# First phase by pairs of token tiles with centered weights and token-major statistics, and a 512-column second product in the experts

## The chip, the cores and the metric

The kernel runs on one core of a Trainium2 chip. The metric is device time in microseconds of one execution; the median of three runs before the change is 1815.59 us (1815.19 to 1815.98).

## The reference

The input is one map of 256 channels and 64 x 64 = 4096 positions ("tokens"). All numbers are float32.

- A layer norm over the 256 channels of each token, then a 1x1 convolution `w_qkv` to q, k and v (8 heads of 32 channels), l2-normalised q and k, `softmax(q k^T * temperature) v` over all 4096 x 4096 pairs, a projection `w_proj`, and the residual.
- A second layer norm over the channels, a gate that picks 2 of 8 experts for each token, and for each expert `gelu(x W1 + b1) W2 + b2` with 1024 hidden channels, weighted by the gate and added to the residual.

## The kernel before

Every float32 operand of a large product is split into a high and a low part of type fp32r (high = the value rounded, low = value minus high), and a product is the sum of three terms: high*high, high*low, low*high. There are three phases, each a block with its own instruction streams for the engines; a block ends when all of its streams have ended.

**First phase, `qkv_phase` (L54 to L470).** Tokens go by 8 blocks of 512 (`x_blk`, 512 KB, two buffers), each in 2 steps of 2 tiles of 128 tokens. For each block:

- TensorE makes the channel means with a matrix of ones (`means`, L227), VectorE subtracts them (`center`, L378), ScalarE copies the high part (`x_high`, L299) and squares (`square_x`, L305), VectorE makes the low part (`x_low`, L384), TensorE makes the variances (`variances`, L234), ScalarE and VectorE make `rstd`.
- For each step TensorE makes q and k (`qk`, L258: 12 products of 512 columns) and v (`v`, L267: 12 of 256 columns). ScalarE squares q and k (L320), VectorE sums them by head (`sums`, L417), ScalarE takes roots (L331), VectorE makes the factor by four small operations (L435 to L446) and multiplies (`normed`, L453, into `hat`). TensorE transposes `hat` (`turn`, L245) into `ps_turn`, ScalarE copies the high part (L311) and VectorE makes the low part (`low`, L407), both into `parts`.
- SyncE stores the `parts` of a block (`store`): for q and for k two stores of 512 KB to `qk_dram` (L185) and three copies of head 0's 32 rows, 64 KB each, into `q_rows` or `k_rows` (L188). Its stream is a loop, in order: wait for `cen_ready` of block b, load `x_blk` of block b + 2 (L194), `store` of block b, which waits for the `low` of that block's last step. In the streams of the computing engines that `low` stands in the first half of the next block.

Ahead of the loop SyncE waits for GpSimd's two memsets of `q_rows` and `k_rows` (L212, L214) and for `shift_rows`, and issues 16 small transfers of them (L173, L175). At the end it waits for all stores.

**Second phase, `attention` inside `back_phase`.** Head 0 is read from the first buffers of `k_rows` and `q_rows`; heads 1 to 7 are loaded from `qk_dram`. ScalarE's exponentials (L663) run through nearly the whole phase. After it come the projection, second norm, gate and the tables of tokens by expert.

**Third phase, `expert_phase` (L1232 to L1539).** 37 tiles of 256 gathered tokens, ordered by expert. For each tile TensorE makes the first product (L1414, 48 products of 256 columns), transposes the next tile's tokens (L1396) and makes the second product (L1426: 8 hidden groups x 2 halves of the tokens x 3 terms = 48 products of 256 columns, summed in one PSUM bank `ps_y`). VectorE adds the bias (`y_bias`, L1524) and multiplies by the gate weight (`y`, L1528); GpSimd gathers (L1346) and scatters (L1368) rows by indirect DMA. In the first tile of each expert, ScalarE and VectorE also split the next expert's weights (L1440, L1444, L1486, L1494).

Of the kernel before, what the change touches and what calls it, by code (L numbers as in the profile page):

```python
# [53 lines left out]
def qkv_phase(nc, x, w_qkv_t, temperature, qk_dram, shift_dram, v_sb, k_rows, q_rows):  # L54

    x_blocks = x.rearrange("(c p) t -> p c t", p=P)
    w_view = w_qkv_t.rearrange("(c p) o -> p c o", p=P)
    TS = TB // P
    STEP = 2
    Q = TS // STEP
# [4 lines left out]
    CHUNK_TERMS = [(c, parts) for c in range(CC) for parts in ((HIGH, HIGH), (HIGH, LOW), (LOW, HIGH))]  # L72
    ROW_PARTS = [(HIGH, LOW, HIGH), (HIGH, HIGH, LOW)]
    STORES = 2 * CC + 2 * len(ROW_PARTS[0])
    with ExitStack() as ctx:
        sb, ps, sem = allocators(nc, ctx)
        w_qkv = sb("w_qkv", [P, CC, 3 * C], F32)
# [11 lines left out]
        x_cen = sb("x_cen", [P, CC, TB], F32)  # L89
        x_parts = sb("x_parts", [P, 2, 2, CC, TB], F32R)  # L90
        x_sq = sb("x_sq", [P, CC, TB], F32)
        std = sb("std", [P, TS], F32)
        rstd = sb("rstd", [P, TS], F32)
        rstd_temp = sb("rstd_temp", [P, TS, NH], F32)
        sq = sb("sq", [P, STEP * QK], F32)
        sum_sq = sb("sum_sq", [P, STEP * NH], F32)
        root = sb("root", [P, STEP * NH], F32)
        norm = sb("norm", [P, STEP * NH], F32)
        guarded = sb("guarded", [P, STEP * NH], F32)
        rnorm = sb("rnorm", [P, STEP * NH], F32)  # L100
        factor = sb("factor", [P, STEP * NH], F32)
        hat = sb("hat", [P, Q, STEP, QK], F32)
        parts = sb("parts", [P, 2, 2, CC, 2, TB], F32R)
        ps_stat = ps("ps_stat", [P, TB], F32)
        ps_qk = ps("ps_qk", [P, Q, STEP, QK], F32)
        ps_v = ps("ps_v", [P, STEP, C], F32)
        ps_turn = ps("ps_turn", [P, 2, CC, ST], F32)
        w_loaded = sem("w_loaded")
        x_even_loaded = sem("x_even_loaded")
        x_odd_loaded = sem("x_odd_loaded")  # L110
        temp_loaded = sem("temp_loaded")
        consts_set = sem("consts_set")
# [5 lines left out]
        mean_ready = sem("mean_ready")  # L118
        w_high_ready = sem("w_high_ready")
        w_low_ready = sem("w_low_ready")  # L120
        cen_ready = sem("cen_ready")
        x_high_ready = sem("x_high_ready")
        x_low_ready = sem("x_low_ready")
        xsq_ready = sem("xsq_ready")
        var_ready = sem("var_ready")
        std_ready = sem("std_ready")
        rstd_ready = sem("rstd_ready")
        rstd_temp_ready = sem("rstd_temp_ready")
        qk_ready = sem("qk_ready")
        sq_ready = sem("sq_ready")  # L130
        sum_ready = sem("sum_ready")
        root_ready = sem("root_ready")
        norm_ready = sem("norm_ready")
        guard_ready = sem("guard_ready")
        rnorm_ready = sem("rnorm_ready")
        factor_ready = sem("factor_ready")
        hat_ready = sem("hat_ready")
        turned = sem("turned")
        high_ready = sem("high_ready")
        low_ready = sem("low_ready")  # L140
        v_ready = sem("v_ready")
        v_copied = sem("v_copied")
        even_stored = sem("even_stored")
        odd_stored = sem("odd_stored")
        ident = sb("ident0", [P, P], F32)
        block = ctx.enter_context(nc.Block())

        x_loaded = [x_even_loaded, x_odd_loaded]
        stored = [even_stored, odd_stored]

        def over_blocks(loop, project):
            project(0, 0, first=True)
            with loop(0, NB // 2 - 1) as i:
                project(i, 1)
                project(i + 1, 0)
            project(NB // 2 - 1, 1, last=True)

        @block.sync  # L160
        def _(sp):
            for buffer_stored in stored:
                sp.sem_inc(buffer_stored, START)
            sp.dma_start(x_blk[:, 0], x_blocks[:, :, 0:TB]).then_inc(x_loaded[0], DMA)
            sp.dma_start(w_qkv[:], w_view).then_inc(w_loaded, DMA)
            sp.dma_start(x_blk[:, 1], x_blocks[:, :, TB:2 * TB]).then_inc(x_loaded[1], DMA)
            sp.dma_start(temp_col[:], temperature).then_inc(temp_loaded, DMA)
            sp.dma_start(temp_row[:, 0:HEADS], temperature.rearrange("h a -> a h").to_broadcast([P, HEADS])
                         ).then_inc(temp_loaded, DMA)
            sp.wait_ge(shift_step, 4)  # L170
# [6 lines left out]

            def store(i, u):
                tokens = bass.ds((2 * i + u) * TB, TB)
                for kind, rows in enumerate((q_rows, k_rows)):  # L180

                    sp.wait_ge(low_ready, START + 2 * Q * (2 * i + u) + 2 * (Q - 1) + kind + 1)
                    for c in range(CC):
                        dst = qk_dram[kind, :, c * P:(c + 1) * P, tokens]
                        sp.dma_start(dst.rearrange("s p t -> p s t").bitcast(F32),  # L185
                                     parts[:, u, kind, c].bitcast(F32)).then_inc(stored[u], DMA)
                    for r, part in enumerate(ROW_PARTS[kind]):
                        sp.dma_start(rows[r * D:(r + 1) * D, 0, tokens].bitcast(F32),  # L188
                                     parts[0:D, u, kind, 0, part].bitcast(F32)).then_inc(stored[u], DMA)

            with sp.Fori(0, NB // 2 - 1) as i:
                for u in range(2):
                    sp.wait_ge(cen_ready, 2 * i + u + 1)
                    sp.dma_start(x_blk[:, u], x_blocks[:, :, bass.ds((2 * i + u + 2) * TB, TB)]  # L194
                                 ).then_inc(x_loaded[u], DMA)
                    store(i, u)
            for u in range(2):
                store(NB // 2 - 1, u)
            for buffer_stored in stored:
                sp.wait_ge(buffer_stored, START + DMA * STORES * NB // 2)  # L200
# [3 lines left out]
        @block.gpsimd  # L204
        def _(pool):
            nc.gpsimd.memset(ident[:], 0.0).then_inc(ident_set, 1)
# [4 lines left out]
            pool.wait_ge(ident_set, 2)  # L211
            nc.gpsimd.memset(q_rows[3 * D:, :].bitcast(F32), 0.0).then_inc(rows_set, 1)  # L212
            pool.wait_ge(rows_set, 1)
            nc.gpsimd.memset(k_rows[3 * D:, :].bitcast(F32), 1.0).then_inc(rows_set, 1)  # L214

        @block.tensor
        def _(pe):
            pe.sem_inc(var_ready, START)
            pe.sem_inc(turned, START)
            pe.wait_ge(consts_set, 1)  # L220

            def means(i, u):
                b = 2 * i + u
                pe.wait_ge(x_loaded[u], DMA * (i + 1))
                pe.wait_ge(std_ready, START + b)
                for c in range(CC):
                    mm = nc.tensor.matmul(ps_stat[:], mean_ones[:], x_blk[:, u, c], start=c == 0, stop=c == CC - 1)  # L227
# [1375 lines left out]
```

## Time and profile before

| | us |
|---|---|
| median of the runs shown | 1815.59 |
| profiled execution, device time | 1817.66 |
| its span (first to last instruction) | 1815.8 |
| end of the first phase (first instructions of the second) | 141.2 |
| experts' first transpose to the end of the span | 1354.2 to 1815.8 |

TensorE is busy 96% of the span, VectorE 81%, ScalarE 74%, GpSimd 13%. These are averages over three phases with different limits; the granted TensorE clock is 0.977 on average. Times in a timeline are microseconds from the start of the span; busy times of TensorE's products overlap, so the pace of a run of products is read from one start to the next.

### The profile page before, as it was taken

The numbers are of one execution on the slowest core, as the hardware profiler recorded it, in microseconds if no ns is written. First come the engines' busy times: TensorE is split into PE (matmuls) and PEld (weight loads), VectorE is DVE, ScalarE is ACT, GpSimd is POOL, SyncE is SP. The second block draws the span as 40 slices with busy tenths as digits, with TensorE's granted clock in tenths as the row PEclk, the third lists the DMA queues.
The fourth block names the chain that finished last, engine by engine and source line by source line (L and its number), as shares of the span: only waits on it lengthen the run. The fifth ranks groups of instructions, "written<-read, shape, count | busy, mean of one in ns | idle before, by whom it ended". The sixth has DMA issues, their size and how long they took to land. (4 is left out here: it accounts for less than half of the span.)

```text
span 1815.8 us, 30457 instructions
## 1 busy us (share of the span) xinstructions
PE 1744.0 (96%) x11420; PEld 1076.0 (59%) x11421; DVE 1464.8 (81%) x1315; ACT 1346.9 (74%) x1812; POOL 238.2 (13%) x242
## 2 busy tenths in 40 slices
PE   7978999999999999999999999999859999999997
PEld 5863444444444444444444444445759999999997
DVE  5877999999999999999999999999765555455543
ACT  4547889888888888888888898895246665655543
POOL 3000000000000000000000000000004454445544
PEclk9998999999999999999999999999859999999998
DMA  2663002002002002002002002003414433344223
GB/s 98 215 212 96 4 1 64 7 1 63 8 1 62 10 1 60 11 1 59 12 1 58 13 1 83 1 1 117 162 46 98 91 68 82 70 93 93 44 44 42
DMA packets 59742, 99.56 MB, mean 55 GB/s; under 512 B 11061, under 2 KB 41525, under 8 KB 58165
## 3 DMA queue, kind: packets, MB, share of 16 engines
q1 hardware_dynamic: 45244, 78.21, 14.8%
q0 software_dynamic: 14400, 20.01, 6.7%
q8 instruction: 65, 1.06, 0.3%
q14 instruction: 33, 0.27, 0.1%
HBM read 59.75 MB, written 35.29 MB: 52 GB/s over the span
## 5 line engine op out<-in xcount | busy, mean ns | idle before, releaser
L663 ACT ACTIVATE probs<-psum 128x1024 f32<-128x1024 f32 x1024 | 967.7, 1036 | 129.7 <-PE psum L571 123.9
L698 DVE TENSOR_TENSOR group_sum<-group_sum,probs 128x2048 f32<-128x2048 f32 x416 | 953.4, 2292 | 41.9 <-ACT probs L663 1.4
L571 PE MATMUL psum<-q_rows,k_rows 128*128 128x512 f32 x2048 | 594.8, 418 | 11.0 <-POOL ident L923 11.0
L571 PEld LDWEIGHTS psum<-q_rows,k_rows 128*128 128x128 f32 x2048 | 350.8, 188 | 372.4 <-ACT probs L663 302.6
L583 PE MATMUL psum<-probs,v_tokens 128*32 128x512 f32 x4096 | 513.0, 601 | 0.0
L1463 ACT ACTIVATE h_raw<-ps_h,b_cur 128x256 f32<-128x256 f32 x296 | 122.3, 464 | 159.5 <-PE ps_h L1414 157.3
L583 PEld LDWEIGHTS psum<-probs,v_tokens 128*32 128x32 f32 x4096 | 98.7, 108 | 223.0 <-issue 169.4
L1513 DVE TENSOR_TENSOR h_parts<-h_raw,h_parts 128x512 fp32r<-128x512 f32 x148 | 102.3, 692 | 133.6 <-ACT h_parts L1468 133.5
L926 POOL MEMSET dump_zero<- 128x512 f32 x1 | 0.5, 530 | 970.4 <-PE psum L571 970.4
L1368 POOL DMA_INDIRECT out<-y,s_cols x74 | 119.7, 1618 | 61.7 <-DVE y L1528 35.6
L1414 PE MATMUL ps_h<-xt_parts,w_first 128*128 128x256 f32 x960 | 120.7, 285 | 1.9 <-DVE xt_parts L1500 1.5
L1414 PEld LDWEIGHTS ps_h<-xt_parts,w_first 128*128 128x128 f32 x960 | 118.4, 191 | 2.7 <-issue 2.7
L1426 PE MATMUL ps_y<-w_first,h_parts 128*128 128x256 f32 x960 | 118.2, 282 | 0.0
L1426 PEld LDWEIGHTS ps_y<-w_first,h_parts 128*128 128x128 f32 x960 | 114.5, 188 | 0.0
L698 DVE TENSOR_TENSOR group_sum<-probs 128x2048 f32<-128x2048 f32 x48 | 109.6, 2283 | 5.6 <-ACT probs L663 5.6
L1414 PE MATMUL ps_h<-xt_parts,w_parts 128*128 128x256 f32 x816 | 100.7, 282 | 0.0
L1426 PE MATMUL ps_y<-w_parts,h_parts 128*128 128x256 f32 x816 | 100.7, 282 | 0.0
L1468 ACT ACTIVATE h_parts<-h_raw 128x512 fp32r<-128x512 f32 x148 | 93.6, 632 | 7.6
L1414 PEld LDWEIGHTS ps_h<-xt_parts,w_parts 128*128 128x128 f32 x816 | 99.1, 188 | 0.0
L1426 PEld LDWEIGHTS ps_y<-w_parts,h_parts 128*128 128x128 f32 x816 | 97.5, 188 | 0.0
L1524 DVE TENSOR_TENSOR y_bias<-ps_y,b_all 128x512 f32<-128x512 f32 x37 | 25.5, 690 | 82.4 <-PE ps_y L1426 82.4
L1346 POOL DMA_INDIRECT x_slots<-tok,g_cols x74 | 75.8, 1024 | 42.3 <-POOL g_cols L1354 30.7
(172 smaller groups left out, 1036.6 us busy)
## 6 DMA issues: line engine op xcount, KB each, us to landing
qk_parts<-parts SPq DMA_DIRECT2D x32, 512.0 KB, 3.4
w_raw<-W SPq DMA_DIRECT2D x16, 1024.0 KB, 5.6
k_rows<-qk_parts SPq DMA_DIRECT2D x21, 512.0 KB
q_rows<-qk_parts SPq DMA_DIRECT2D x7, 1024.0 KB
x_blk<-x SPq DMA_DIRECT2D x8, 512.0 KB, 3.7
x_blk<-x_rows SPq DMA_DIRECT2D x8, 512.0 KB, 5.5
out<-x_res SPq DMA_DIRECT2D x8, 512.0 KB, 3.2
tok<-x_tok SPq DMA_DIRECT2D x8, 512.0 KB, 3.4
```

The costliest lines, as they stand in the source:

```text
L571: mm = nc.tensor.matmul(ps_s[:, unit % NS, j * TB:(j + 1) * TB], k_rows[:, h % 2, kt * P:(kt + 1) * P], q_rows[:, h % 2, q0:q0 + TB], star ...
L583: mm = nc.tensor.matmul(ps_o[j * D:(j + 1) * D, :], v_sb[:, kt, h * D:(h + 1) * D], probs[:, m % NP, j * TB:(j + 1) * TB], start=kt == 0, ...
L663: nc.scalar.activation(probs[:, m % NP, half * HQ:(half + 1) * HQ], ps_s[:, unit % NS], ACT.Exp).then_inc(exp_done, 1)
L698: nc.vector.tensor_tensor(group_sum[:, (NG * n + g) % 2], first, probs[:, m % NP], ALU.add).then_inc(add_done, 1)
L1346: nc.gpsimd.indirect_dma_start(out=x_slots[:, c], out_offset=None, in_=tok_dram[:, :], in_offset=bass.IndirectOffsetOnAxis(ap=columns[:, c ...
L1368: nc.gpsimd.indirect_dma_start(out=acc_dram[:, :], out_offset=bass.IndirectOffsetOnAxis(ap=s_cols[:, c:c + 1], axis=0), in_=y[:, c], in_of ...
L1414: mm = nc.tensor.matmul(ps_h[:, jb, k], w1[u][:, a, c, j * P:(j + 1) * P], xt[:, b, c], start=n == 0, stop=n == CC * len(TERMS) - 1)
L1426: mm = nc.tensor.matmul(ps_y[:, s], h[:, a, j, s * P:(s + 1) * P], w2[u][:, b, j], start=j == 0 and n == 0 and s == 0, stop=j == HJ - 1 an ...
L1463: last = nc.scalar.activation(h_raw[:, jb % 2, k], ps_h[:, jb, k], ACT.Gelu, bias=b1_cur[:, u, j:j + 1])
L1468: nc.scalar.activation(h[:, HIGH, jb * PAIR:(jb + 1) * PAIR], h_raw[:, jb % 2], ACT.Copy).then_inc(h_high, 1)
L1513: nc.vector.tensor_tensor(h[:, LOW, jb * PAIR:(jb + 1) * PAIR], h_raw[:, jb % 2], h[:, HIGH, jb * PAIR:(jb + 1) * PAIR].bitcast(F32), ALU. ...
L1524: nc.vector.tensor_tensor(y_bias[:], ps_y[:], b2_all[:, bass.ds(e, 1)].to_broadcast([P, CH, C]), ALU.add).then_inc(bias_added, 1)
```

## The change

- **Weights centered once.** The mean over the input channels is taken out of `w_qkv` at the start (`center_w`), so q, k and v come from the raw `x`. `means`, `center`, `square_x` and `variances` of each block go.
- **Statistics from a token-major copy.** A second input `x_pos` holds x by token. `load_rows` loads 512 KB of it per block into `x_row`; VectorE takes `bn_stats` and `bn_aggr` of the four tiles (`statistics`).
- **GpSimd makes the low part of x** (`low_x`, one per block); its first one stands ahead of the two memsets.
- **Order by pairs.** The streams are written out over 16 pairs of token tiles n = 0 to 15 (two in each block), with two buffers of `ps_qk`, `ps_v` and `hat`.
- **Stores.** The six copies of head 0's rows go first, then the four stores to `qk_dram`, those without head 0's rows (32 of 256 channels). The phase's end waits for the row copies alone; the attention's SyncE (ahead of head 1's loads) and its VectorE (ahead of the first write of `out_all`, which lies where `parts` lay) wait for the stores.
- **Experts.** The second product takes 2 products in place of 3: low*high of 256 columns and high*(high, low) of 512 columns, into two halves of a bank; one more addition (`y_sum`) brings the halves together.

SyncE's loop, the phase's end, and `store`:

```diff
+            for b in range(NB):
+                if b + 2 < NB:
+                    sp.wait_ge(x_low, b + 1)
+                    load_x(b + 2)
+                    sp.wait_ge(stats_done, b + 1)
+                    load_rows(b + 2)
+                store(b)
             for u in range(2):
-                store(NB // 2 - 1, u)
-            for buffer_stored in stored:
-                sp.wait_ge(buffer_stored, START + DMA * STORES * NB // 2)
+                sp.wait_ge(row_stored[u], DMA * ROW_STORES * NB // 2)
...
+            def store(b):
+                for kind, rows in enumerate((q_rows, k_rows)):
+                    sp.wait_ge(low_done, 2 * (PAIRS * b + PAIRS - 1) + kind + 1)
+                    for r, part in enumerate(ROW_PARTS[kind]):
+                        sp.dma_start(rows[r * D:(r + 1) * D, 0, tokens].bitcast(F32),
+                                     parts[0:D, u, kind, 0, part].bitcast(F32)).then_inc(row_stored[u], DMA)
+                for kind in range(2):
+                    for c in range(CC):
+                        first = D if c == 0 else 0
+                        dst = qk_dram[kind, :, c * P + first:(c + 1) * P, tokens]
+                        sp.dma_start(dst.rearrange("s p t -> p s t").bitcast(F32),
+                                     parts[first:, u, kind, c].bitcast(F32)).then_inc(stored[u], DMA)
```

GpSimd, after its identity matrix:

```diff
+            low_x(0)
+            pool.wait_ge(x_low, 1)
             nc.gpsimd.memset(q_rows[3 * D:, :].bitcast(F32), 0.0).then_inc(rows_set, 1)
             pool.wait_ge(rows_set, 1)
             nc.gpsimd.memset(k_rows[3 * D:, :].bitcast(F32), 1.0).then_inc(rows_set, 1)
+            pool.wait_ge(rows_set, 2)
+            for b in range(1, NB):
+                low_x(b)
```

TensorE's order:

```diff
+            for n in range(NP):
+                pe.wait_ge(x_low, n // PAIRS + 1)
...
+                product(ps_qk, n, QK_COLS).then_inc(qk_ready, 1)
...
+                product(ps_v, n, V_COLS).then_inc(v_ready, 1)
...
+                if n > 0:
+                    turn(n - 1)
+            turn(NP - 1)
```

ScalarE's order:

```diff
+            for n in range(NP):
+                b, p = n // PAIRS, n % PAIRS
+                square(n)
+                if p == 0 and b + 1 < NB:
+                    split_x(b + 1)
+                copy_v(n)
+                roots(n)
+                if n > 0:
+                    split(n - 1)
+                if p == 0 and b + 1 < NB:
+                    deviation(b + 1)
+            split(NP - 1)
```

VectorE's statistics and order:

```diff
+            def statistics(b):
+                dve.wait_ge(row_loaded[b % 2], DMA * (b // 2 + 1))
...
+                for s in range(TS):
+                    last = nc.vector.bn_stats(stats[:, s], x_row[:, b % 2, s])
...
+                for s in range(TS):
+                    last = nc.vector.bn_aggr(moments[:, s], stats[:, s])
...
+            for n in range(NP):
+                b, p = n // PAIRS, n % PAIRS
+                sums(n)
+                if b + 1 < NB:
+                    if p == 0:
+                        statistics(b + 1)
+                    else:
+                        deviations(b + 1)
+                normed(n)
+                if n > 0:
+                    low(n - 1)
+            low(NP - 1)
```

The experts' second product and its sum:

```diff
-                        for n, (a, b) in enumerate(TERMS):
-
-                            mm = nc.tensor.matmul(ps_y[:, s], h[:, a, j, s * P:(s + 1) * P], w2[u][:, b, j],
-                                                  start=j == 0 and n == 0 and s == 0,
-                                                  stop=j == HJ - 1 and n == len(TERMS) - 1, skip_group_check=True)
+                        rows = slice(s * P, (s + 1) * P)
+
+                        nc.tensor.matmul(ps_y[:, s, HIGH], h[:, LOW, j, rows], w2[u][:, HIGH, j],
+                                         start=j == 0, stop=False, skip_group_check=True)
+                        mm = nc.tensor.matmul(ps_y[:, s], h[:, HIGH, j, rows], w2[u][:, :, j],
+                                              start=False, stop=j == HJ - 1, skip_group_check=True)
...
-                nc.vector.tensor_tensor(y_bias[:], ps_y[:], b2_all[:, bass.ds(e, 1)].to_broadcast([P, CH, C]), ALU.add
-                                        ).then_inc(bias_added, 1)
-                dve.wait_ge(bias_added, START + t + 1)
+                nc.vector.tensor_tensor(y_bias[:], ps_y[:, :, HIGH], b2_all[:, bass.ds(e, 1)].to_broadcast([P, CH, C]),
+                                        ALU.add).then_inc(bias_added, 1)
+                dve.wait_ge(bias_added, t + 1)
+                nc.vector.tensor_tensor(y_sum[:], y_bias[:], ps_y[:, :, LOW], ALU.add).then_inc(y_summed, 1)
```

## Rows read from the trace of the kernel before

**Rows 1.** Stretches of the first phase: PE, PEld, DVE, ACT, POOL busy (count), clock, DMA share, GB/s.
```profile
14.00:126.00 112.00, 109.82 (x660) 92.69 (x660) 88.28 (x153) 63.28 (x116) 1.44 (x1) 1.00 0.51 173
```

**Rows 2.** Chain of work that ended last, one expert tile: start us, us, what.
```profile
1678.26 5.70 PE ps_y L1426 x48
```

**Rows 3.** Timeline of one first-phase block, TensorE: start us, us, engine, line, operation.
```profile
70.23 1.47 PEld L267 LDWEIGHTS ps_v<-w_parts,x_parts 128*128 128x128 f32 x12
...
71.63 2.63 PEld L258 LDWEIGHTS ps_qk<-w_parts,x_parts 128*128 128x128 f32 x12
...
74.31 1.98 PEld L234 LDWEIGHTS ps_stat<-mean_ones,x_sq 128*128 128x128 f32 x16
...
76.13 0.94 PEld L245 LDWEIGHTS ps_turn<-ident,hat 128*128 128x128 f32 x8
```

**Rows 4.** Timeline of the same block, VectorE.
```profile
75.96 1.22 DVE L417 TENSOR_REDUCE sum_sq<-sq 128x32 f32<-128x1024 f32 x1 [0.55 <-ACT sq L320]
...
77.48 0.19 DVE L435 TENSOR_TENSOR norm<-root,rstd 128x32 f32<-128x32 f32 x1
...
78.64 1.23 DVE L453 TENSOR_TENSOR hat<-ps_qk,factor 128x1024 f32<-128x1024 f32 x1
...
79.79 1.28 DVE L407 TENSOR_TENSOR parts<-ps_turn,parts 128x512 fp32r<-128x512 f32 x2
```

**Rows 5.** SyncE's queue in one block, and all q row copies (ns min/median/max).
```profile
66.39 0.93 SPq L185 DMA_DIRECT2D qk_parts<-parts  x2
67.44 2.71 SPq L188 DMA_DIRECT2D q_rows<-parts  x3
...
74.36 0.42 SPq L194 DMA_DIRECT2D x_blk<-x  x1
...
L188 SPq DMA_DIRECT2D q_rows<-parts x24: 529/782/1235, 39.8 to 134.7; - x24
```

**Rows 6.** Two stretches of that block, columns as in rows 1.
```profile
67.00:75.00 8.00, 8.00 (x49) 6.92 (x48) 6.38 (x10) 5.03 (x9) 0.00 (x0) 1.00 0.88 309
75.00:78.00 3.00, 3.00 (x29) 3.00 (x29) 2.35 (x7) 1.89 (x5) 0.00 (x0) 1.00 0.59 182
```

**Rows 7.** DMA issues on the page: count, size, median us to landing.
```profile
x_blk<-x SPq DMA_DIRECT2D x8, 512.0 KB, 3.7
```

**Rows 8.** Timeline of phase 2's statistics, VectorE.
```profile
1283.58 1.41 DVE L1069 BATCH_NORM_STATS2 stats<-x_res 128x6 f32<-128x256 f32 x4
...
1285.01 0.38 DVE L1075 BATCH_NORM_AGGREGATE moments<-stats 128x2 f32<-128x6 f32 x4
```

**Rows 9.** Timeline of the start: GpSimd, ScalarE, SyncE.
```profile
1.54 6.92 POOL L212 MEMSET q_rows<- 32x8192 f32 x1
...
8.24 1.28 ACT L361 ACT_TABLE_LOAD   x1 [8.09 <-DMA w_qkv<-w_qkv_t]
...
10.93 1.04 ACT L299 ACTIVATE x_parts<-x_cen 128x1024 fp32r<-128x1024 f32 x1
...
15.74 0.30 SPq L173 DMA_DIRECT2D shift<-shift_rows  x1
...
24.77 0.43 SPq L194 DMA_DIRECT2D x_blk<-x  x1
```

**Rows 10.** Timeline of the first phase's end.
```profile
127.81 1.22 DVE L453 TENSOR_TENSOR hat<-ps_qk,factor 128x1024 f32<-128x1024 f32 x1
...
131.59 0.89 SPq L185 DMA_DIRECT2D qk_parts<-parts  x2
...
136.54 2.80 SPq L188 DMA_DIRECT2D k_rows<-parts  x3
141.22 1.28 ACT L663 ACT_TABLE_LOAD   x1 [9.53 <-PEq L75]
```

**Rows 11.** A stretch of the first phase's end, columns as in rows 1.
```profile
130.00:131.00 1.00, 1.00 (x5) 0.66 (x4) 0.13 (x1) 0.60 (x1) 0.00 (x0) 0.50 0.49 119
```

**Rows 12.** Timeline of a tile that splits weights, VectorE.
```profile
1540.55 0.69 DVE L1528 TENSOR_TENSOR y<-y_bias,w_cols 128x512 f32<-128x512 f32 x1
```

More of the change, by code:

```diff
@@ L101, in qkv_phase @@
+        guarded = sb("guarded", [P, STEP, NH], F32)
+        rnorm = sb("rnorm", [P, STEP, NH], F32)
         factor = sb("factor", [P, STEP * NH], F32)
[L102 to L109, printed above, removed]
@@ L144, in qkv_phase @@
-        odd_stored = sem("odd_stored")
-        ident = sb("ident0", [P, P], F32)
-        block = ctx.enter_context(nc.Block())
[L148 to L158, printed above, removed]
+        root_done = sem("root_done")
@@ new lines, in copy_v, with roots @@
+            def copy_v(n):
+                b, p = n // PAIRS, n % PAIRS
+                act.wait_ge(rstd_done, b + 1)
+                act.wait_ge(v_ready, n + 1)
+                for s in range(STEP):
+                    tile = p * STEP + s
+                    last = nc.scalar.activation(v_sb[:, b * TS + tile], ps_v[:, n % 2, s], ACT.Copy,
+                                                scale=rstd[:, b % 2, tile:tile + 1])
+                last.then_inc(v_copied, 1)
+            def roots(n):
+                if n > 0:
+                    act.wait_ge(norm_done, n)
+                act.wait_ge(summed, n + 1)
+                nc.scalar.activation(root[:].rearrange("p s h -> p (s h)"), sum_sq[:], ACT.Sqrt
+                                     ).then_inc(root_done, 1)
@@ new lines, in split @@
+            def split(n):
+                b, p = n // PAIRS, n % PAIRS
+                for kind in range(2):
+                    act.wait_ge(turned, 2 * n + kind + 1)
+                    if b >= 2:
+                        act.wait_ge(stored[b % 2], DMA * 2 * CC * (b // 2))
+                        act.wait_ge(row_stored[b % 2], DMA * ROW_STORES * (b // 2))
+                    nc.scalar.activation(parts[:, b % 2, kind, :, HIGH, p * ST:(p + 1) * ST], ps_turn[:, kind],
+                                         ACT.Copy).then_inc(high_done, 1)
@@ new lines, in low @@
+            def low(n):
+                b, p = n // PAIRS, n % PAIRS
+                tokens = slice(p * ST, (p + 1) * ST)
+                for kind in range(2):
+                    dve.wait_ge(high_done, 2 * n + kind + 1)
+                    nc.vector.tensor_tensor(parts[:, b % 2, kind, :, LOW, tokens], ps_turn[:, kind],
+                                            parts[:, b % 2, kind, :, HIGH, tokens].bitcast(F32), ALU.subtract
+                                            ).then_inc(low_done, 1)
@@ L541, in attention, with wait_for_parts @@
     LOADS = 6 * DMA
+    def wait_for_parts(engine):
+        for stored in parts_stored:
+            engine.wait_ge(stored, DMA * 2 * CC * NB // 2)
     def sync(sp):
@@ L1548, in program @@
     with ExitStack() as ctx:
-        sb, _, _ = allocators(nc, ctx)
+        sb, _, sem = allocators(nc, ctx)
+        parts_stored = [sem(f"parts{u}_stored") for u in range(2)]
         ident = sb("ident", [P, P], F32)
```

480 lines of the change are left out of this document (207 added, 273 removed).

## The prediction

> **What bounds the kernel now.** I read the busy times by stretch first, because the change touches two phases with different limits. In the first phase's steady part, 14 to 126 us, TensorE is busy 109.8 of 112 us, VectorE 88 and ScalarE 63, and the DMA engines half the time [rows 1]: TensorE sets the pace, 112 / 8 = 14 us a block. The chain of waits that ended last then shows the experts: TensorE's two products follow each other without a gap, 37 tiles long, and the second takes 5.70 us a tile [rows 2]. The second phase, between them, is not changed; it only starts earlier or later. Third, SyncE's queue and the DMA share inside one block, since the new order hangs on them. The q part of the block's last low part is ready at about 66.2; the queue issues four stores and six row copies from 66.39 on and only at 74.36 the next load of x [rows 5]. In 67 to 75 the DMA engines move 309 GB/s, 2.47 MB, which is the block's stores and copies (4 x 0.524 + 6 x 0.066 = 2.49 MB); the 0.524 MB of x move in the 3 us after it, 182 x 3 = 0.55 MB [rows 6]. So a load issued behind the stores gets its bytes behind theirs: x is there 3.7 us after its issue [rows 7], at 78.06, which is 11.9 us after the low part that let the stores go. TensorE wanted it after its turn and v product, at 76.13 + 0.94 + 1.47 = 78.5 [rows 3]: before, this loop has next to no slack.
>
> **The work of a pair.** What the change takes off TensorE is real. A pair costs it 2.68 us for q and k (from 71.63 to 74.31), 1.47 for v and 0.94 for the turn [rows 3], 5.1 us; a block 10.2, against 14. VectorE, for a pair: sums to norm 1.52 us (75.96 to 77.48; ScalarE's root and the deviations lie inside), norm to the product `hat` 1.16, `hat` 1.15, low parts 1.28 [rows 4], 5.1 us; every other pair has the statistics as well, 1.41 for `bn_stats` and 0.38 for `bn_aggr` with a start of 0.02 between, 1.81 us [rows 8], in place of the 0.38 of deviations. A block is 5.1 + 6.5 = 11.6 us of VectorE. If nothing else bound, VectorE would set the pace at 11.6 us.
>
> **The loop that binds instead.** SyncE's order is load of block b + 2, then `store(b)`, so the load of block 3 stands behind `store(0)`. That store waits for `low(1)`, which now stands at the end of pair 2 on VectorE. The loaded block is wanted at the start of pair 4: ScalarE's `split_x` behind `square(4)`, with `copy_v`, `roots` and `split` queued behind it, and VectorE's `statistics` behind `sums(4)`, with `normed(4)` and `low(3)` behind it, the `low` that lets `store(1)` go. Only pair 3, 5.1 us, lies between release and need; before, nearly a whole block lay there. From the release (t = 0, q's low part done):
>
> - first issue 0.2, first bytes at 0.8 (66.2, 66.39 and the stretch from 67) [rows 5, 6];
> - six row copies and four stores. Head 0's rows are out of the stores, so these are 2 x 0.524 + 2 x 0.393 + 0.393 = 2.23 MB, at 309 GB/s 7.2 us: to 8.0;
> - x: as in rows 6, 3.1 us from the last store's bytes to its landing (75.0 to 78.06): 11.1;
> - `x_row`, issued right behind x: 0.524 MB at 309 GB/s, 1.7: landed at 12.8;
> - statistics 0.05 + 1.81, norm to `hat` 1.16, `hat` 1.15, first half of the low parts 0.66: 4.83, and the next release is there.
>
> One turn of the loop is 12.8 + 4.8 = 17.6 us. `norm` starts 1.7 + 1.86 = 3.6 us after x has landed, so ScalarE's `split_x`, 1.04 [rows 9], leaves 2.5 us for `copy_v` and `roots`: the token-major load is what ends last. Bounds: if a load's bytes did not queue behind the stores, its landing would be issue + 3.7; the issues are then 0.2 + 6 x 0.53 (the shortest row copy) + 4 x 0.47 + 0.42, so 5.7 + 3.7 = 9.4, and the turn is 14.2. If each row copy keeps its median of 0.78 [rows 5] with the stores held back behind all six (4.9 + 0.6 for the first bytes, 1.84 MB at 309 GB/s in 5.9, then 3.1 and 1.7), the rows land at 16.2 and the turn is 21. I take 17.6, since it uses the bytes and the rate of the nearest traffic.
>
> The Trainium skill, page "DMA: Bandwidth & Descriptors", section "Queues, rings and completion order", says that each DMA engine takes a queue's descriptors in ring order. By that rule the lower bound, 14.2, falls away and 17.6 stands; the two stretches in rows 6 agree (0.55 MB after 2.47 MB, not among them).
>
> **The start.** Block 2's loads stand behind SyncE's 16 small transfers, and these wait for both memsets, which now stand behind `low_x(0)`. x is now the second load, 1.05 MB with what is ahead of it; before, the second load ended 1.31 MB and was there at 8.1 [rows 9], so I put x at 7.0. Table load 1.28 and `split_x` 1.04: 9.3. `low_x` on GpSimd is shown nowhere: its memset of 8192 elements takes 6.92 us, 0.845 ns an element, so 0.87 us from below for 1024 and 6.92 from above; I take three streams at that pace, 2.6, which is near to what the row gives. Memsets 2 x 6.92: 25.7. From the first small transfer to the next load 15.74 to 24.77, 9.0: 34.7. x then lands at 38.4, `x_row` 1.7 later, and 4.83 after that comes the first release: 44.9. The weights' means, centering and splitting lie beside the memsets, with 11 us to spare. Later `low_x` are covered: they start after `split_x` at 12.1 of a turn, and TensorE wants the result after the next `hat`, near 17 plus a turn of 0.94; only from 5.8 us on would they show.
>
> **The end.** Loads 3 to 7 give five turns: 44.9 + 5 x 17.6 = 132.9 is the release in pair 12. Then three pairs: `hat(13)` 4.45 later (0.6 of low parts, 1.52, 1.16, 1.15). For pair 14 TensorE has waited idle for `hat(12)` (0.7 ahead of the release). In the old end, some 3.5 us after its last product, the granted clock was 0.50, the 1.2 GHz level [rows 11]; turn and q, k product take 3.6 at the full clock, 7.2 at half, and I give them 6.0. From the product's end to `sums` 1.65 (74.31 to 75.96) and then 3.83 on VectorE: `hat(14)` at 10.8. For pair 15, v, turn and product (5.1), 1.65 and 3.83: 15.9. From `hat` to SyncE's first issue 2.56 (129.03 to 131.59), ten issues 7.75 (131.59 to 139.34) [rows 10], 0.3 to leave the block: 26.5. The phase ends at 159.4, against 141.2: **+18.2 us**. The new waiting at the end saves little: before, SyncE issued until 139.34 and waited 1.8 us more for the copies; now copies land early but the four stores are still issued ahead of the wait, so 1.8 us is all, and it is in the sum. The stores' rest flows beside the attention's first scores, whose data is in place; the two waits for it stand before head 1's loads and before the first `out_all`, both a head away.
>
> **The experts.** A product of 512 columns takes (74.31 - 71.63) / 12 = 0.223 us [rows 3], one of 256 takes 5.70 / 48 = 0.119 [rows 2]. Sixteen pairs: 16 x 0.342 = 5.47 against 5.70, 0.2 us a tile, 37 tiles: -7.5 us. The new sum is one more VectorE operation like `y`, 0.69 [rows 12]. TensorE's next second product waits for it, but with the tile's first product (48 x 0.119 = 5.7) in between; only once, at the very end, it is on the path: +0.7. In the seven tiles that split weights, `y` stands among VectorE's weight pieces and ahead of the next low part of h, so 0.69 more there delays that tile's chain: from 0 to 7 x 0.69 = 4.8; I take half, 2.3. Together **-4.5 us**.
>
> **Sum.** +18.2 - 4.5 = +13.7. The profiled execution took 1817.66 us, 2.07 above the median: 1831.4 there, so 1829 for the median.
>
> **Rivals.**
> - *The loads are in time* (12%, the other side): VectorE's pace of 11.6 holds. Five turns are 58 us in place of 88, 13.7 - 30 = -16.3: about 1799. It needs `x_row` landed 11.6 - 4.8 = 6.8 us after the release; against it, 2.23 MB of stores alone take 7.2. The total is faster from a turn of 14.9 downward, a landing 10.1 after the release.
> - *Loads pass the stores* (11%): the lower bound, turn 14.2: 13.7 - 17 = -3.3, about 1812. For it: x alone landed 3.7 after its issue each time [rows 7]; against it, the order of the bytes in rows 6.
> - *TensorE stays at 1.2 GHz* (5%): it idles some 6 us a turn, and rows 11 show what such a pause does. A block at half pace is 20.4 us: five turns 14 us longer, 1843. Against it: its work of a turn is wanted only when the loads are in.
> - *The 512-column product does not gain* (2%): at three times 0.119 per pair the 7.5 us are not there: 1837.
>
> The forecast has 70%, its own range 1819 to 1842 (turn 16.3 to 19.8, start and end 3 us either way). The range 1809 to 1842 takes in the second rival. A change of 0.2% (3.6 us) is what measurement can tell. Faster: the first rival, most of the second, 0.20; same 0.08; slower 0.72.
>
> **What would show it.** In the changed profile: VectorE's statistics idle 5 us or more before each even pair, released by the load of `x_row`; loads landing 11 to 13 us after the release; distance between `statistics` of blocks 3 to 7 of 17.6 us; first-phase end near 159; TensorE under 70% busy in it, against 98%; the experts' second product 5.47 us. A distance near 11.6 with VectorE without idle time would make the prediction wrong.

## The result, and the profile after

The changed kernel takes 1847.43 us (1847.24 to 1847.48, four runs) where the kernel before takes 1815.78 beside it: 1.0173 times as long, 95% interval 1.0161 to 1.0185. The forecast was 1829, with a range to 1842: the side came out and the loop that binds is the one that was forecast, but its turn is longer. The profiled span is 1845.4 us against 1815.8, and its 29.6 us divide so:

| stretch | before | after | difference | forecast |
|---|---|---|---|---|
| start to SyncE's first row copy | - | 42.9 | - | 44.9 |
| five turns of the loop | - | 103.0 (20.6 each) | - | 88.0 (17.6 each) |
| last of these releases to the phase's end | - | 28.4 | - | 26.5 |
| first phase, whole | 141.2 | 174.4 | +33.1 | +18.2 |
| phase's end to the experts' first product | 1215.6 | 1216.2 | +0.7 | 0 |
| experts' first product to the last `y` | 447.3 | 443.1 | -4.2 | -4.5 |

The rest, 11.7 us behind the last `y`, is the same in both. So the miss is in the first phase, which ends 15.0 us later than forecast, and within it in the five turns, 15.0; the start's -2.0 and the end's +1.9 cancel. A further 2.3 us of the miss in the median lie outside the kernel's work: the forecast took 2.07 us off because the profiled execution before lay that much above its median, and the changed kernel's lies 0.2 below.

The release is the moment at which `low` has finished q's part and SyncE may issue the block's copies. SyncE's queue in one turn of the changed kernel (start, us, engine, line, operation), to be laid beside [rows 5]:

```profile
83.48 1.78 SPq L163 DMA_DIRECT2D q_rows<-parts  x3
85.30 1.86 SPq L163 DMA_DIRECT2D k_rows<-parts  x3
87.20 3.39 SPq L169 DMA_DIRECT2D qk_parts<-parts  x4
90.64 1.45 SPq L151 DMA_DIRECT2D x_blk<-x  x1
92.13 1.27 SPq L154 DMA_DIRECT2D x_row<-x_pos  x1
103.61 1.78 SPq L163 DMA_DIRECT2D q_rows<-parts  x3
```

VectorE's timeline in the same turn; `low` of the pair (L423), which lets the copies go, is its last operation:

```profile
90.34 1.22 DVE L391 TENSOR_REDUCE sum_sq<-sq 128x32 f32<-128x1024 f32 x1 [1.33 <-ACT sq L295]
98.68 1.41 DVE L367 BATCH_NORM_STATS2 stats_c<-x_row 128x6 f32<-128x256 f32 x4 [7.13 <-DMA x_row<-x_pos]
100.12 0.38 DVE L373 BATCH_NORM_AGGREGATE moments_c<-stats_c 128x2 f32<-128x6 f32 x4
100.42 0.47 DVE L398 TENSOR_TENSOR norm<-root,rstd 128x32 f32<-128x32 f32 x1
...
101.76 1.22 DVE L413 TENSOR_TENSOR hat<-psum,factor 128x1024 f32<-128x1024 f32 x1
102.90 1.28 DVE L423 TENSOR_TENSOR parts<-psum,parts 128x512 fp32r<-128x512 f32 x2
```

The circle is to be seen whole: release at 83.45, copies, stores, the two loads, `x_row` there at 98.65 (15.2 after the release), 4.9 us of VectorE, and the next release. VectorE waits 7.1 us for the load. Over the five turns `x_row` is there 15.0 to 16.3 us after the first copy's issue, 15.7 on the mean. Two lines of the waits of the first phase (total, times, longest) say that the load is waited for in each turn, and once or twice ahead of them:

```profile
ACT x_parts L283 <- DMA x_blk<-x: 42.9, 7, 8.3
DVE stats_c L367 <- DMA x_row<-x_pos: 40.6, 6, 8.3
```

The DMA engines in that turn (columns as in [rows 1], to be laid beside [rows 6]):

```profile
84.00:88.00 4.00, 4.00 (x16) 3.45 (x15) 3.81 (x10) 1.20 (x3) 0.00 (x0) 0.57 0.38 93
88.00:95.00 7.00, 7.00 (x46) 6.23 (x45) 2.22 (x3) 1.03 (x1) 0.00 (x0) 1.00 0.95 295
```

In the first 4 us 0.37 MB pass, at 93 GB/s: that is the six row copies (0.39 MB) and next to nothing else. Then stores and loads pass at 295. The forecast had the copies flow along with the stores at 309. The clock in the first stretch begins at 0.50, the 1.2 GHz level, after TensorE's pause; TensorE is not what ends last here: VectorE has its sums at 91.6 and then waits for `x_row`, and from there to the release it waits for nothing. So the clock costs the turn nothing.

The phase's end, SyncE and the attention's first instruction, which answer to [rows 10]:

```profile
164.22 4.11 SPq L163 DMA_DIRECT2D q_rows<-parts  x3
168.38 1.85 SPq L163 DMA_DIRECT2D k_rows<-parts  x3
170.27 3.47 SPq L169 DMA_DIRECT2D qk_parts<-parts  x4
```

ScalarE's timeline there, the attention's first table:

```profile
174.35 1.28 ACT L649 ACT_TABLE_LOAD   x1 [9.99 <-PEq L70]
```

### The profile page after: what moved, and what is told of

Its sections match the earlier page's. It is cut to its first block and busy times, and to the rows that moved or that the text cites. A ratio compares the mean times of both kernels' runs of the same rounds, so it can differ in the third digit from the quotient of the medians.

```text
span 1845.4 us, 28732 instructions
## 1 busy us (share of the span) xinstructions
PE 1726.1 (94%) x10676; PEld 1038.2 (56%) x10677; DVE 1492.2 (81%) x1403; ACT 1339.2 (73%) x1805; POOL 261.0 (14%) x250
## 5 line engine op out<-in xcount | busy, mean ns | idle before, releaser
L557 PE MATMUL psum<-q_rows,k_rows 128*128 128x512 f32 x2048 | 595.3, 418 | 11.6 <-POOL ident L911 11.4
L1358 POOL DMA_INDIRECT out<-y,s_cols x74 | 125.4, 1694 | 73.0 <-DVE y L1521 55.7
L1418 PE MATMUL ps_y<-w_first,h_parts 128*128 128x512 f32 x320 | 112.0, 392 | 0.0
L1418 PE MATMUL ps_y<-w_parts,h_parts 128*128 128x512 f32 x272 | 95.2, 392 | 0.0
L1416 PE MATMUL ps_y<-w_first,h_parts 128*128 128x256 f32 x320 | 91.2, 285 | 0.0
L238 PE MATMUL psum<-w_parts,x_parts 128*128 128x512 f32 (+1 forms) x384 | 79.5, 366 | 2.6 <-DVE w_parts L359 2.6
```

What stands on the lines that cost most here:

```text
L238: mm = nc.tensor.matmul(out[:, n % 2, s], x_parts[:, b % 2, xa, c, tile], w_parts[:, wa, c, cols], start=m == 0, stop=m == 2 * len(TERMS) - 1)
L557: mm = nc.tensor.matmul(ps_s[:, unit % NS, j * TB:(j + 1) * TB], k_rows[:, h % 2, kt * P:(kt + 1) * P], q_rows[:, h % 2, q0:q0 + TB], star ...
L1358: nc.gpsimd.indirect_dma_start(out=acc_dram[:, :], out_offset=bass.IndirectOffsetOnAxis(ap=s_cols[:, c:c + 1], axis=0), in_=y[:, c], in_of ...
L1416: nc.tensor.matmul(ps_y[:, s, HIGH], h[:, LOW, j, rows], w2[u][:, HIGH, j], start=j == 0, stop=False, skip_group_check=True)
L1418: mm = nc.tensor.matmul(ps_y[:, s], h[:, HIGH, j, rows], w2[u][:, :, j], start=False, stop=j == HJ - 1, skip_group_check=True)
```

## The experiments

**Theory:** the loads of x stand behind a block's copies and stores in SyncE's queue and are wanted in the same turn; the six small copies, issued ahead, pass nearly alone and put everything behind them off. **Rivals:** the bytes alone fill the engines, whatever the order; or VectorE, GpSimd's new work or the clock sets the turn.

**1. Loads two blocks ahead of the stores.**

```diff
+            load(2)
+            load(3)
             for b in range(NB):
-                if b + 2 < NB:
-                    (wait, load_x(b + 2), wait, load_rows(b + 2))
+                if b + 4 < NB:
+                    load(b + 4)
                 store(b)
```

(`load(b)` stands for the two loads with their two waits.)

> SyncE issues the two loads of block b + 4 ahead of store(b) instead of those of block b + 2; nothing else differs from the changed kernel. Theory A (the turn of 20.6 us is release, six row copies one after the other, four stores, then the loads that VectorE waits for): the loads leave the loop, VectorE's own work sets the pace at 11.6 us a block (the block's 3.28 MB at the 295 GB/s of the stores would take 11.1), five turns save 45 us, about 1802, and VectorE's idle time before the statistics goes from 40.6 us to under 5. Rival B (TensorE, granted the half clock after each pause, sets the pace): its work of a block at half clock is 20.4 us whether the loads come early or not; the turn stays at 19 to 21 and the time within 5 us of 1847. Rival C (the queue carries 164 GB/s on average and no more): turn 20, about 1845.

Measured: 1801.27 us, ratio to the kernel before 0.9923 (0.9907 to 0.9938). The first turn takes 12.9 us, each of the other four 11.3:

```profile
67.69 1.78 SPq L163 DMA_DIRECT2D q_rows<-parts  x3
...
79.04 1.78 SPq L163 DMA_DIRECT2D q_rows<-parts  x3
...
90.41 1.79 SPq L163 DMA_DIRECT2D q_rows<-parts  x3
```

Its busy times from 60 to 80 us, columns as before:

```profile
60.00:80.00 20.00, 18.20 (x117) 15.89 (x117) 19.47 (x46) 13.18 (x25) 4.81 (x2) 1.00 0.92 284
```

Now VectorE is busy 19.5 of 20 us and the DMA engines 92%: the same bytes in 11.3 us that took 20.6. The bytes alone do not set the turn of 20.6; the order does. VectorE's and GpSimd's work is the same in both kernels, so they do not set it either. By the same run the change without its late loads is 0.8% faster than the kernel before.

**2. Loads one block ahead only** (block b + 3's loads before block b's stores; the edit is shown against experiment 1).

```diff
-            load(3)
             for b in range(NB):
-                if b + 4 < NB:
-                    load(b + 4)
+                if b + 3 < NB:
+                    load(b + 3)
                 store(b)
```

> e1 with loads one block ahead only: block b+3's loads stand before block b's copies and stores in SyncE's queue, and only block 2's loads are issued before the loop. Theory (the load is late because it is issued behind the same release's copies and stores and wanted in the same turn): one block ahead it has a whole turn, x_row of the next block lands some 4 to 7 us after its issue and is never waited for in the loop; turns 11.3 to 11.8 us, total 1800 to 1804 us. Rival (the queue is so full of stores that a load needs over a turn to land even so): turns of 13 us or more, total over 1810 us.

Measured: 1800.26 us, 0.9916 (0.9902 to 0.9929), turns of 11.35 us but for the first (12.9). `x_row` lands 6.9 us (median) after its issue and is waited for once, at the start (1.7 us). One block of distance in the queue is enough here.

**3. The loads on another queue, at the same moment** (ScalarE issues them after the release; copies and stores stay on SyncE).

```diff
+            def load(b):
+                act.wait_ge(low_done, 2 * PAIRS * (b - 2))
+                act.wait_ge(x_low, b - 1)
+                act.dma_start(x_blk[:, b % 2], ...)
+                act.wait_ge(stats_done, b - 1)
+                act.dma_start(x_row[:, b % 2], ...)
...
+                if p == 0 and 0 < b < NB - 2:
+                    load(b + 2)
```

> The changed kernel, with the loads of x for blocks 3 to 7 issued from ScalarE's queue at the same point in time (after the release of the block that SyncE puts ahead of them), so that they stand behind no copy and no store of their own queue. Theory (the order within SyncE's queue makes the load late, not the bytes alone): the loads share the engines with the stores, x_row lands 6 to 10 us after the release, turn 11.4 to 15 us, total 1803 to 1822 us. Rival (the DMA engines are full, and a load is served no sooner by another queue): turn 17 us or more, total above 1829 us.

Measured: 1809.35 us, 0.9967 (0.9953 to 0.9981); the five turns 13.45 us each. The load is now issued 0.6 us after the release, and VectorE takes it up without a wait:

```profile
90.23 1.21 DVE L400 TENSOR_REDUCE sum_sq<-sq 128x32 f32<-128x1024 f32 x1
91.36 1.40 DVE L376 BATCH_NORM_STATS2 stats_c<-x_row 128x6 f32<-128x256 f32 x4
```

The same copies and stores pass at the same time, and the loads are there all the same. What made them late was their place behind copies and stores in one queue. The 2.1 us over experiment 1's turn are another wait: ScalarE stands at the release until it can issue the loads, the square (L295) behind them is late, and VectorE's sums wait for it:

```profile
84.00 1.03 ACT L295 ACTIVATE sq<-psum 128x1024 f32<-128x1024 f32 x1 [4.10 <-issue]
85.06 1.22 DVE L400 TENSOR_REDUCE sum_sq<-sq 128x32 f32<-128x1024 f32 x1 [2.13 <-ACT sq L295]
```

The Trainium skill, page "DMA: Bandwidth & Descriptors", section "Queues, rings and completion order", has each engine take its descriptors from one queue in order and alternate between queues that have work; 20.6 us on the one queue and 13.45 on two agree with it.

**4. Each kind's stores ahead of its copies, loads still behind.**

```diff
                 for kind, rows in enumerate((q_rows, k_rows)):
                     sp.wait_ge(low_done, ...)
-                    (three row copies)
-                for kind in range(2):
                     (two stores)
+                    (three row copies)
```

> For q and for k the two stores go before the three row copies again, as in the kernel before; the loads stay behind all ten. Theory A, its term that failed (the six copies were taken to flow at 309 GB/s together with the stores, but ahead of the stores they pass alone, 0.37 MB in 4 us, 93 GB/s): the stores' bytes now flow while the copies are issued, x_row lands 12.5 to 13.5 us after the release instead of 15.2, the turn is 17.5 to 18.5 and the time 1832 to 1837. If instead the loads themselves are slower in this kernel, or TensorE's clock sets the pace (B): turn 20 to 21, 1845 to 1849.

Measured: 1836.76 us, 1.0114 (1.0099 to 1.013); the turn 18.4 us. The same ten transfers in another order take 2.2 us less, so what they cost is not their bytes alone. `x_row` lands 13.2 to 14.4 us after the release, 13.6 on the mean.

**5. No copy inside the loop** (all 48 at the phase's end; one execution, of which only the turn is read). Nothing keeps a block's `parts` until its rows are copied, so head 0's rows are those of later blocks.

```diff
             def store(b):
-                (waits and six row copies)
+                sp.wait_ge(low_done, 2 * (PAIRS * b + PAIRS))
                 (four stores)
             for b in range(NB):
                 (loads of b + 2)
                 store(b)
+            for b in range(NB):
+                (six row copies of b)
...
-                        act.wait_ge(row_stored[b % 2], DMA * ROW_STORES * (b // 2))
```

> The changed kernel, with no row copy inside the loop: each release issues its four stores and the loads behind them, on SyncE as before, and all 48 copies are issued at the end of the phase. The copies of blocks 0 to 5 so take values of blocks 6 and 7, and head 0's attention is another; only the turn of the loop is read from this run, the total is longer by 48 issues at the phase's end (about 29 us). Theory (the six copies pass alone ahead of the stores and put everything behind them off by their whole 3.7 us of issue): x_row lands 11 to 12.5 us after the release, not 15.2, the turn falls from 20.6 to 16.5 to 17.4 us. Rival (the copies cost only their bytes, 0.37 MB at some 300 GB/s, 1.2 us): turn 19 to 19.8 us.

Measured: five turns of 17.25 us on the mean (43.26 to 129.49). One of them, SyncE:

```profile
77.92 3.31 SPq L165 DMA_DIRECT2D qk_parts<-parts  x4
81.27 1.86 SPq L151 DMA_DIRECT2D x_blk<-x  x1
83.17 1.13 SPq L154 DMA_DIRECT2D x_row<-x_pos  x1
95.16 1.86 SPq L165 DMA_DIRECT2D qk_parts<-parts  x3
```

and the load taken up on VectorE:

```profile
89.67 1.41 DVE L368 BATCH_NORM_STATS2 stats_c<-x_row 128x6 f32<-128x256 f32 x4 [4.13 <-DMA x_row<-x_pos]
```

SyncE waits here for k's part of `low` too, 0.6 us after q's, and the turn holds these 0.6. So the landing is the better measure, counted from the first issue: `x_row` is there after 11.8 us (11.4 to 12.1 in the five turns), where the changed kernel has 15.7. The copies put it off by 3.9 us a turn, where their bytes at the stores' rate are worth 1.3. From its first copy to its first store SyncE spends 3.7 to 4.6 us in the changed kernel, 3.9 on the mean: they cost their time of issue.

**6. The copies on ScalarE's queue,** at the same moment as SyncE's stores.

```diff
                 if p == 0 and b + 1 < NB:
                     deviation(b + 1)
+                if p == 0 and b > 0:
+                    copy_rows(b - 1)
```

> The changed kernel, with the six row copies of a block issued from ScalarE's queue, not from SyncE's; stores and loads keep their order on SyncE. Theory (the six copies pass alone for some 4 us ahead of the stores, at 93 GB/s, and the load behind everything pays it): now they flow beside the stores, the turn falls from 20.6 us to that of the prediction's own sum, 17.0 to 18.0 us; with five turns and an end some 2 us shorter, 1847 - 15 = 1829 to 1834 us. Rival (the copies' time is no part of the load's way, the stores and the DRAM side alone are): turn 20 us or more, total 1843 to 1848 us.

Measured: 1852.11 us, 1.0196 (1.0179 to 1.0213); turns of 18.7 to 19.4 us. Both turn and total miss what was expected, and the trace says why. ScalarE in one turn, and VectorE's sums behind it:

```profile
80.32 2.34 ACTq L326 DMA_DIRECT2D q_rows<-parts  x3
82.70 4.43 ACTq L326 DMA_DIRECT2D k_rows<-parts  x3
87.23 1.02 ACT L291 ACTIVATE sq<-psum 128x1024 f32<-128x1024 f32 x1 [9.37 <-issue]
88.29 1.22 DVE L399 TENSOR_REDUCE sum_sq<-sq 128x32 f32<-128x1024 f32 x1 [7.40 <-ACT sq L291]
```

The loads did land sooner: `x_row` was issued at 85.85 and took 7.5 us (median), which is 12.4 after the first store (80.92), and VectorE waits for it once in the whole phase. But ScalarE stands 2.5 us until the release, six issues beside the stores hold it 6.8 us more (alone on SyncE 3.6), the square behind them is late, and VectorE's sums wait 7.4 us for it. One wait was traded for another. The five turns are some 9 us shorter together; the total is longer because the same waits come twice more behind the last load (7.6 and 7.4 us), and from the last of these releases to the phase's end it is 42 us in place of 28.4.

**7. The end waits for all stores** (experiment 1 with the change's last part undone).

```diff
             for u in range(2):
                 sp.wait_ge(row_stored[u], DMA * ROW_STORES * NB // 2)
+                sp.wait_ge(stored[u], DMA * 2 * CC * NB // 2)
```

> The kernel with the loads two blocks ahead of the stores (e1), but at the phase's end SyncE waits for all stores again, as the kernel before does, not for head 0's rows alone. Theory: the last block's four stores (issued over 3.5 us, landing 4.4 to 5.1 us after) end behind the row copies, and nothing else holds the attention's first loads: about 3 to 4 us more than e1, 1804 to 1805 us. Rival: the attention's first work waits for something else at that point (its table, the last values), and the time stays within 1 us of e1's 1801.3.

Measured: 1805.69 us, 0.9945 (0.9932 to 0.9959), 4.4 more than experiment 1. From the last block's first copy to the attention's first instruction it is 13.9 us (118.11 to 132.00), in experiment 1 9.4. Where the stores are issued last, as in the change, awaiting only head 0's rows is worth about 4.5 us.

**8. Another order at the start** (experiment 1, with block 2's loads ahead of the shift's small transfers, and GpSimd's first memset ahead of its first subtraction).

```diff
+            load(2)
             (sixteen transfers of the shift)
-            load(2)
             load(3)
...
-            low_x(0)
             nc.gpsimd.memset(q_rows[3 * D:, :].bitcast(F32), 0.0)
+            low_x(0)
             nc.gpsimd.memset(k_rows[3 * D:, :].bitcast(F32), 1.0)
```

> e1 with another order at the start: GpSimd sets q_rows before block 0's low part and k_rows behind it, and SyncE issues block 2's loads ahead of the sixteen DMAs of the shift. Theory (the start is held by GpSimd's 14 us of memsets, behind which block 1's low part waits, and by block 2's loads at 32 to 34 us behind the shift's DMAs): block 1's low part begins near 19.5 us, not 23.6, x_row of block 2 is there before it is wanted, the first release comes 6 to 8 us earlier than e1's 43.5, total 1793 to 1796 us. Rival: TensorE or VectorE holds the start anyway, release after 41, total 1799 to 1802 us.

Measured: 1793.67 us, 0.9875 (0.9859 to 0.989): the fastest of all, 22 us less than the kernel before. The first release comes at 36.7 us, 6.8 earlier than in experiment 1, and no load of `x_row` is waited for. Which of the two edits gives how much was not taken apart.

**9. The last block's copies on ScalarE's queue,** on top of experiment 8.

```diff
             split(NP - 1)
+            copy_rows(NB - 1)
```

> e6 (loads two blocks ahead, other order at the start) with the last block's six row copies issued from ScalarE's queue while SyncE issues its four stores. In e6 the last copies take 5.5 us to issue, behind the stores of the block before, and SyncE waits for them only after 3.5 us more of issuing stores. Theory: the rows land 3 to 5 us earlier, 1789 to 1791 us. Rival (the copies get no quicker beside the stores, or the phase's end is held by something else): within 1 us of e6's 1793.7.

Measured: 1795.53 us, 0.9889 (0.9872 to 0.9905), no better than experiment 8. The six issues take 9.4 us beside the stores:

```profile
108.90 3.25 ACTq L339 DMA_DIRECT2D q_rows<-parts  x3
112.19 6.08 ACTq L339 DMA_DIRECT2D k_rows<-parts  x3
122.66 1.28 ACT L668 ACT_TABLE_LOAD   x1 [13.53 <-PEq L70]
```

13.8 us from the first copy to the attention, against 9.6 in experiment 8. As in 6, small copies from a second queue are slowed by stores on the first.

**10. The low part of x on VectorE** (experiment 1, GpSimd keeps only its memsets).

```diff
         def _(pool):
-            low_x(b) for each block
         def _(dve):
+            nc.vector.tensor_tensor(x_parts[:, b % 2, LOW], x_blk[:, b % 2], ..., ALU.subtract)
```

> e1 with the low part of x on VectorE (about 1.2 us for 128x1024, as its other subtraction of that size) and none on GpSimd in the loop. Theory (with the loads ahead VectorE sets the turn, at 19.1 to 19.5 us busy of 20): turn 11.3 + 1.2 = 12.5 us, 6 turns some 7 us longer, less up to 4 us at the start, where block 1's low part no longer stands behind GpSimd's memsets: 1804 to 1808 us. Rival (GpSimd's subtraction holds VectorE up by about as much, as the lone operations of 2 us beside it at the start suggest): turn 11.3 us or less, total 1796 to 1801 us.

Measured: 1809.62 us, 0.9967 (0.9955 to 0.998), 8.4 more than experiment 1 and 1.6 above what was expected. Three of the five turns take 12.3 us, nearly as the sum has it (11.3 and the 1.2 of the subtraction). In the first, of 14.6, VectorE's sums wait 2.2 us for ScalarE's square, and in the fourth, of 13.6, 1.2 us; each time ScalarE was waiting for TensorE's product, at a granted clock of 0.50 to 0.58 in the stretch before. The 4.5 us for which block 2's `x_row` is waited for lie ahead of the first release. GpSimd's part of the change is worth its place once VectorE sets the pace.

**11. The experts' product alone,** in the kernel before.

```diff
-  three products of 256 columns
+  one of 256 columns (low*high), one of 512 (high*(high, low)), and y_sum
```

> The kernel before with the experts' part of the change alone (products of 256 and 512 columns, the additional sum). The trace of the changed kernel has 11.745 us from tile to tile against 11.90, so 37 x 0.155 = 5.7 us less; the additional sum adds 0.7 at the end and delays the tiles that split weights: 3 to 4 us less, 1812. If the gain in the changed kernel's third phase hangs on what the first phase does, 1815.6 within 1 us.

Measured: 1810.14 us, 0.997 (0.9959 to 0.9982), 5.7 less than the kernel before, more than the 3 to 4 expected. In its trace the experts take 5.1 us less, in the changed kernel's 4.2.

## Why the prediction was wrong in size

**The loop that binds instead** was the right mechanism, by experiments 1 and 3: with the loads out from behind the stores the whole loss is gone. The five turns, `x_row` as the load that ends last, and VectorE's 4.83 us from the load to the next release (4.9 measured), stand. Of the signs that the text named, VectorE's waits (7.1 to 8.3 us a turn) and TensorE's share (59% of the phase) came; the landing at 11 to 13 us and the turn of 17.6 did not.

**The step that failed** is the second one of the turn: "six row copies and four stores ... 2.23 MB, at 309 GB/s 7.2 us". It took the rate of [rows 6], where stores stood first in the queue and the copies behind them, for a queue where the copies stand first. Issued first, each takes 0.6 us of SyncE and they fill 0.38 of the engines' time. The 0.39 MB cost 3.9 us (experiment 5), not 1.3. That is 2.6 of the 2.9 us by which `x_row` landed later on the mean than 12.8 (15.7); the remaining 0.3 were not taken apart. The text had this case, as its upper bound (rows at 16.2, turn 21); measured were 15.7 and 20.6, with turns from 20.0 to 21.2. "I take 17.6, since it uses the bytes and the rate of the nearest traffic" was the choice that missed: the nearest traffic had another order, and the order was what the change altered. The range was then closed at a turn of 19.8, inside that bound. Even with the stores ahead of the copies again (experiment 4) `x_row` lands at 13.6, 0.8 behind the sum; why is open.

**The start** came 2.0 early. ScalarE loaded its table at 0.74, beside the load of x, where 1.28 had been put behind it; x itself came at 5.7 where 7.0 was forecast. GpSimd's subtraction took 2.35 us against the estimate of 2.6. Block 2's loads so went out at 32.0 instead of 34.7; 0.7 of this was lost again on the way to the release, which was not followed up. What the forecast called the start's order, memsets and small transfers ahead of block 2's loads, is confirmed by experiment 8, which takes 6.8 us out of it.

**The end** came 1.9 late, nearly all in the ten issues: 9.5 us against the 7.75 of [rows 10]. The first three copies of the last block, right behind the stores of the block before, take 4.11 us, where such three take 1.8 in the turns. That the new waiting "saves little" holds against the old end, as meant: SyncE's last issue ends 0.6 us ahead of the phase's end, before 1.9. Against waiting for all stores in the new order, a comparison that the text did not make, it saves 4.5 us (experiment 7).

**The experts** came to -4.2 against -4.5, and that is luck: two terms were too large, and their errors nearly cancelled. TensorE's chain of waits in the changed kernel:

```profile
1784.50 5.75 PE ps_h L1404 x48
1796.25 5.75 PE ps_h L1404 x48
1808.00 5.75 PE ps_h L1404 x48
```

A tile takes 11.75 us, where the kernel before takes 11.86 (two tiles from 1755.11 to 1778.83 in its chain): 0.11 less, not 0.23. From the second tile to the last, those that split weights included, the 35 steps are 5.3 us shorter, 0.15 each; so the 2.3 us put on the splitting tiles were not there to set against it. The first tile took 0.5 longer. At the very end the sum costs its 0.7:

```profile
1831.53 0.69 DVE L1515 TENSOR_TENSOR y_bias<-ps_y,b_all 128x512 f32<-128x512 f32 x1 [2.60 <-PE ps_y L1418]
1832.25 0.69 DVE L1518 TENSOR_TENSOR y_sum<-y_bias,ps_y 128x512 f32<-128x512 f32 x1
1832.98 0.69 DVE L1521 TENSOR_TENSOR y<-y_sum,w_cols 128x512 f32<-128x512 f32 x1
```

**The rivals.** That the loads pass the stores did not happen on one queue; experiment 3 shows a turn with the loads let past, 13.45, where 14.2 had been worked out, but what ends last there is ScalarE's square. That the loads are in time is what experiments 1 and 2 built, 1801 and 1800 where 1799 had been worked out. TensorE at 1.2 GHz did occur, after each wait, and was not what set the turn. That the 512-column product does not gain did not come true either: experiment 11 is 5.7 us faster, if by half of what the sum had for a tile.

## What to carry to other kernels

When an order of transfers changes, price each by its new place in the queue: the rate read from one mixture did not hold for another here, and the small copies at the head of the queue cost their issue time (3.9 us a turn), not their bytes (1.3). Look for the load that is issued behind a store which its own consumer lets go; if both lie in one turn of the loop, they make a circle, and one block of distance in the queue took it apart here. Moving issues to a computing engine moved their waiting there too: six issues beside a stream of stores held ScalarE 7 us, and even two loads cost the turn 2 us.

## What was not expected of the hardware

VectorE stood still beside GpSimd. GpSimd at the start of the changed kernel:

```profile
16.23 7.21 POOL L215 MEMSET k_rows<- 32x8192 f32 x1
23.52 2.34 POOL L204 TENSOR_TENSOR x_parts<-x_blk,x_parts 128x1024 fp32r<-128x1024 f32 x1
```

VectorE at that time, and the same two lines a pair later:

```profile
21.35 2.14 DVE L403 TENSOR_SCALAR guarded<-norm 128x32 f32<-128x32 f32 x1
23.52 0.35 DVE L405 RECIPROCAL rnorm<-guarded 128x32 f32<-128x32 f32 x1
23.90 2.01 DVE L408 TENSOR_TENSOR factor<-rnorm,rstd_temp 128x32 f32<-128x32 f32 x1
...
28.88 0.18 DVE L403 TENSOR_SCALAR guarded<-norm 128x32 f32<-128x32 f32 x1
...
29.48 0.20 DVE L408 TENSOR_TENSOR factor<-rnorm,rstd_temp 128x32 f32<-128x32 f32 x1
```

Operations of 0.2 us take 2, and each ends 0.05 us after GpSimd's own end (23.44 and 25.86); the reciprocal between them is not held. In the loop the same is seen in `norm`, 0.47 in place of 0.19, which ends at 100.89 where GpSimd's subtraction ends at 100.84. The Trainium skill, page "SBUF — State Buffer", section "SBUF: two separate sides", names a pair of ports that GpSimd and VectorE hold in turn, each for a whole instruction, VectorE when it works in a two-port mode or has two inputs in SBUF beside a GpSimd operation that reads SBUF. The ends of `factor` and `norm` agree with it; which mode `guarded` ran in beside the memset, the profile does not tell. Experiment 10, which takes GpSimd's subtraction out of the loop, has `norm` at 0.19 on average from 60 to 100 us; the 0.3 us a turn are a quarter of what the subtraction costs on VectorE.
